# Attention scores from two float32r parts of queries and keys instead of three bf16 parts

## The chip, the cores and the metric

The kernel runs on one core of a Trainium2 chip. The metric is the device time of one execution, in microseconds (us). Engines are called as in the profile: PE is TensorE (PEld its weight loads), DVE is VectorE, ACT is ScalarE, POOL is GpSimd, SP is SyncE, which here issues transfers.

## The reference

A small language-model block over 32 sequences ("batches" in the kernel) of 256 tokens with 128 features:

```python
h = tok(x)                                  # embedding row, grouped causal convolution of 2 taps, relu
h = h + attn(_layernorm(h), Wq, Wk, Wv, rel_pos_bias)
h = h + ffn(_layernorm(h), gate_weight, w1, w2)

# attn: 8 heads of 16 features
scores = jnp.einsum('bhid,bhjd->bhij', q, k) * scale + bias[None]
attn = jax.nn.softmax(scores, axis=-1)
out = jnp.einsum('bhij,bhjd->bhid', attn, v)

# ffn: top 2 of 16 experts; an expert's output is made from the mean of its hidden rows
h = jax.nn.silu(jnp.einsum('td,efd->tef', x, w1))
h_mean = jnp.einsum('tef,te->ef', h, mask) / counts
y_mean = jnp.einsum('ef,edf->ed', h_mean, w2)
out = jnp.einsum('tk,tkd->td', routing_w, y_mean[top_idx])
```

All inputs and outputs are float32. The choice of experts depends on the attention's output, so the scores are needed to nearly full float32 accuracy.

## The kernel before, in words

One core goes through the 32 batches in a software pipeline that is written out by hand: every engine runs a list of steps, and in step s it works on several batches at different stages (`at(3)` is batch s + 3, `at(-2)` is batch s - 2). Steps -6 to 3 are written out, then a hardware loop takes four steps a turn, six turns on TensorE, ScalarE and GpSimd, five on VectorE and SyncE, and the last steps are written out again. The order inside a step is fixed by the source text of each engine's `step` function, and engines meet through counting semaphores. After the batches a second stage treats the routed rows, expert by expert.

For batch s + 3, a step makes queries and keys for all 8 heads as one 128 x 512 result in PSUM (two float32 matmuls, L1245), and then splits each number x into three bf16 parts whose sum is nearly x:

- part 0: ScalarE casts the result (L860, semaphore `part1_done`);
- the rest: VectorE subtracts part 0 from the result (L1014, `rest_done`), 128 x 512 float32 in SBUF;
- part 1: ScalarE casts the rest (L888, `part2_done`), late in its step, after the fourth `center`;
- part 2: GpSimd subtracts part 1 from the rest (L767, `split_pool`), behind `rstd` of batch s + 4 (L760).

Then SyncE copies the parts inside SBUF (L678), into a stack in which the 16 features of a head stand once for each pair of parts that is to be multiplied. `TERMS` lists six pairs, so the stack has 6 x 16 = 96 rows, and 12 transfers of 64 KB fill it (six pairs, a query and a key side). Two stacks alternate. The transfers wait for `split_pool` and for the last scores matmul of the batch that used that stack two batches ago. One more semaphore, `stacked`, tells TensorE that they have landed. In step s TensorE multiplies the stack of batch s + 1, one head at a time, two matmuls a head of 96 rows, 128 query columns and 256 key columns (L1139). All heads of a batch lie side by side in the same 96 rows.

VectorE reads each half of a head's scores once, adds the position bias and takes the row maximum (L975). TensorE turns the scores over (L1153), ScalarE takes the exponential (L832), TensorE multiplies with the values (L1176). `score(h)` on TensorE may only start when VectorE has emptied head h - 2. Also in a step: VectorE normalises rows (`xn`, L1043, which waits for GpSimd's `rstd`), chooses the experts of batch s - 2 (L337 to L360) and computes where batch s - 3 is to be scattered (`slot_i`, L397). GpSimd then issues the four scatters of that batch (L749), and behind them L757, L760 and L767. The other work on SyncE's queue in a step is the load of the tokens (L662) and of a piece of the expert weights (L668).

Buffers: `arena` is 32 KB a partition, needed whole only at the end for the weights `w2`. During the batches it holds the two stacks, the bias and the two buffers of the rest.

## Time and profile before

| | |
|---|---|
| Median of 3 runs | 717.46 us (716.33 to 718.56) |
| Profiled execution, first to last instruction | 717.1 us, 0.4 below the median |
| PE busy, by modelled ends | 606.2 us, 4522 matmul records |
| DVE busy | 526.4 us |
| ACT busy | 469.8 us |
| POOL busy | 296.0 us |
| Chain that ended last: PE, DVE, issue, POOL | 47%, 21%, 15%, 10% |
| Granted TensorE clock, mean | 0.960 |

The batches take roughly the first 520 us and the experts the rest. "Busy" is the sum of an engine's instruction times; for PE the ends are modelled, so that its share is no measure of how full it is. The chain of waits is followed back from the last instruction, at each point to whatever released it. A number in square brackets behind a row of the timeline is the time for which the engine stood idle in front of it, and who ended that. A float32 matmul that is no transpose shows as two records (two passes), a bf16 matmul or a transpose as one.

### The profile page before, as it was taken

Reading aid. Unit: us, or ns where it says so; the run is one execution under the profiler, and the core shown is the slowest. Engines: PE = TensorE matmul, PEld = TensorE weight load, DVE = VectorE, ACT = ScalarE, POOL = GpSimd, SP = SyncE. Lnnn points to the kernel's source line nnn. Section 1 sums busy time; section 2 is a strip of 40 time slices with the busy share of each in tenths; the row PEclk is TensorE's granted clock in tenths of the full one; section 3 lists DMA queues with packets and bytes.
Section 4 is the critical chain, followed back from the end, with each engine's and each line's share of the span. In section 5 each row is a group of like instructions: output and inputs, shape, how many; then the busy total and the mean of one; then the engine's idle time right before and its main releaser. Section 6 shows DMA issues by size and latency. Waiting matters only on the chain.

```text
span 717.1 us, 18308 instructions
## 1 busy us (share of the span) xinstructions
PE 606.2 (85%) x4522; PEld 403.7 (56%) x4523; DVE 526.4 (73%) x2379; ACT 469.8 (66%) x1107; POOL 296.0 (41%) x508
## 2 busy tenths in 40 slices
PE   3879988888887888888778888899629999999947
PEld 2647766565675666667556666666414444444423
DVE  4367887877886886887688887888485777777775
ACT  1338877766775866677676777678816777777700
POOL 4222355554554545455455555555647730000000
PEclk9989999999998999999999999999958999999979
DMA  2443343232433233233223333231036642222108
GB/s 56 144 110 87 77 104 100 77 95 66 100 95 84 79 83 94 74 94 98 72 76 92 92 92 84 66 82 45 30 102 167 164 113 67 68 67 69 33 1 234
DMA packets 109138, 63.37 MB, mean 88 GB/s; under 512 B 14326, under 2 KB 105987, under 8 KB 109083
## 3 DMA queue, kind: packets, MB, share of 16 engines
q1 hardware_dynamic: 100594, 49.61, 27.0%
q0 software_dynamic: 6176, 12.66, 6.0%
q10 hardware_dynamic: 2313, 0.53, 0.4%
q14 instruction: 41, 0.34, 0.2%
q8 instruction: 14, 0.23, 0.1%
HBM read 23.87 MB, written 13.71 MB: 52 GB/s over the span
## 4 chain that ended last, share of the span: by engine, by line
PE 47%; DVE 21%; issue 15%; POOL 10%; DMA 2%; ACT 2%; DVEq 1%; ACTq 1%; SPq 0%; POOLq 0%
PE ps_score L598 9%; PE ps_turn L598 9%; POOL expert_rows L749 5%; DVE scored L975 5%; PE ps_turn L1153 5%; PE ps_score L1139 5%; PE ps_val L1176 4%; PE bank_b L1245 4%; POOL rstd L760 3%; PE bank_a L1201 2%; DVE xn L1043 2%; DVE largest_at L345 1%; DVE row_max L975 1%; DMA bias_t<-in_L_attn_rel_pos_bias 1%; DVE o_norm L1059 1%
## 5 line engine op out<-in xcount | busy, mean ns | idle before, releaser
L975 DVE CUSTOM_DVE_ANT_0 scored<-ps_score,arena 128x256 f32<-128x256 f32 x512 | 202.8, 414 | 39.2 <-PE ps_score L1139 21.0
L832 ACT ACTIVATE probs<-ps_turn 128x512 f32<-128x512 f32 x256 | 152.5, 601 | 94.7 <-PE ps_turn L1153 76.1
L749 POOL DMA_INDIRECT expert_rows<-xn,slot_i x128 | 127.6, 997 | 100.6 <-DVE slot_i L397 69.6
L1153 PE MATMUL ps_turn<-ident,scored 128*128 128x128 f32 x1024 | 157.8, 277 | 0.7 <-ACT probs L832 0.6
L1139 PE MATMUL ps_score<-arena 96*128 96x256 bf16 x512 | 101.3, 280 | 46.4 <-DVE row_max L975 40.7
L533 DVE TENSOR_TENSOR scored<-scored,probs 128x512 f32 x144 | 99.7, 692 | 44.8 <-ACT probs L450 44.6
L1153 PEld LDWEIGHTS ps_turn<-ident,scored 128*128 128x128 f32 x1024 | 121.1, 143 | 7.9 <-ACT probs L832 1.4
L824 ACT ACTIVATE scored<-scored,minus_max 128x256 f32<-128x256 f32 x256 | 115.4, 504 | 0.0
L1139 PEld LDWEIGHTS ps_score<-arena 96*128 96x128 bf16 x512 | 38.5, 99 | 80.2 <-DVE row_max L975 58.6
L598 PE MATMUL ps_score<-w1T,probs 128*128 x144 | 73.8, 608 | 0.2 <-issue 0.2
L598 PE MATMUL ps_turn<-w1T,probs 128*128 x144 | 72.6, 600 | 0.0
L1176 PE MATMUL ps_val<-probs,v_op 128*32 128x256 f32 x1024 | 70.2, 392 | 0.0
L450 ACT ACTIVATE probs<-ps_score 128x512 f32<-128x512 f32 x72 | 43.0, 598 | 17.0 <-PE ps_score L598 14.8
L450 ACT ACTIVATE probs<-ps_turn 128x512 f32<-128x512 f32 x72 | 43.0, 597 | 16.6 <-PE ps_turn L598 16.6
L767 POOL TENSOR_TENSOR qk_part<-arena,qk_part 128x512 bf16<-128x512 f32 x32 | 37.2, 1163 | 29.5 <-ACT qk_part L888 29.5
L1161 PE MATMUL ps_turn<-maxT,minus_sel 128*128 128x512 bf16 x128 | 49.3, 385 | 0.0
L1043 DVE TENSOR_SCALAR xn<-hres,moments,rstd 128x128 f32 (+1 forms) x64 | 20.9, 369 | 34.4 <-POOL rstd L760 34.1
L1014 DVE TENSOR_TENSOR arena<-bank_b,qk_part 128x512 f32<-128x512 f32 x32 | 22.1, 692 | 28.4 <-ACT qk_part L860 26.6
L975 DVE DVE_READ_ACCUMULATOR2_ANT row_max<- 128x1 f32 x512 | 42.5, 83 | 0.0
L1176 PEld LDWEIGHTS ps_val<-probs,v_op 128*32 128x32 f32 x1024 | 27.0, 110 | 27.4 <-issue 15.6
L432 POOL DMA_DIRECT2D arena<-in_L_ffn_w x64 | 31.9, 498 | 17.9 <-DVE gates L513 6.2
L1245 PE MATMUL bank_b<-xnT,wqkT 128*128 128x256 f32 x128 | 37.6, 421 | 1.2 <-ACT xnT L853 1.2
(219 smaller groups left out, 996.3 us busy)
## 6 DMA issues: line engine op xcount, KB each, us to landing
arena<-qk_part SPq DMA_DIRECT2D x384, 64.0 KB
probs<-expert_rows SPq DMA_DIRECT2D x72, 64.0 KB, 1.8
xnT<-expert_rows SPq DMA_DIRECT2D x72, 64.0 KB, 1.8
tok<-in_x SPq DMA_DIRECT2D x32, 128.0 KB
w_in<-in_L_ffn_w SPq DMA_DIRECT2D x32, 128.0 KB, 3.5
arena<-in_L_ffn_w POOLq DMA_DIRECT2D x64, 64.0 KB, 2.2
out<-hres SPq DMA_DIRECT2D x16, 256.0 KB, 2.7
expert_rows<-xn,slot_i POOLq DMA_INDIRECT x128
```

Source lines behind the costliest of these rows:

```text
L450: act.activation(hidden[u % 2], up_ps[u % 4][:, :], ACT.Silu).then_inc(S["silu_done"], 1)
L533: v.tensor_tensor(here, here, hidden[u % 2], ALU.add).then_inc(S["summed"], 1)
L598: pe.matmul(up_ps[u % 4][:, :], blockT[u % 4], w1T[:, bass.ds(at, F)], start=True, stop=True).then_inc(S["up_mm"], 1)
L749: g.indirect_dma_start(expert_rows[0:ZERO_ROW, :], bass.IndirectOffsetOnAxis(slot_i[b.par][:, c:c + 1], 0), xn2[b.par][:, t, :], None).the ...
L824: ins = act.activation(part, part, ACT.Identity, bias=minus_max[b.par][:, t, h - CENTERED_FROM:h - CENTERED_FROM + 1])
L832: act.activation(probs[:, h, :], ps_turn[h % 2][:, :], ACT.Exp).then_inc(S["exp_done"], 1)
L975: v.tensor_tensor_reduce(scored[:, b.par, h, t * T:(t + 1) * T], ps_score[h % 2][:, t * T:(t + 1) * T], bias[:, h, u:u + T], 1.0, LOW, ALU ...
L1139: mm = pe.matmul(ps_score[h % 2][:, t * T:(t + 1) * T], st[:, 0, h, t * P:(t + 1) * P], st[:, 1, h, :], start=True, stop=True)
L1153: mm = pe.matmul(bank[:, j * T + t * P:j * T + (t + 1) * P], scored[:, b.par, h, t * T + j * P:t * T + (j + 1) * P], ident[:, :], start=(j ...
L1161: mm = pe.matmul(bank[:, :].rearrange("p (j t) -> p j t", j=NT), minus_sel[:, h, :], maxT[b.par][:, :].unsqueeze(1).broadcast_to([P, NT, T ...
L1176: mm = pe.matmul(ps_val[VW * q:VW * (q + 1), group * T:(group + 1) * T], v_op[b.quarter][:, j, h, :], probs[:, h, j * T:(j + 1) * T], star ...
L1245: mm = pe.matmul(qk_ps[:, side * T:(side + 1) * T], wqkT[:, side, :], xnT[b.par][:, :], start=True, stop=True)
```

## The change

Queries and keys are split into two parts of the type float32r in place of three of bf16. ScalarE writes part 0 straight from PSUM as float32r, VectorE subtracts it and writes the difference as part 1. The steps L888 on ScalarE and L767 on GpSimd are gone, and SyncE waits for `rest_done`, VectorE's subtraction. Four products of parts are left, so a head takes 64 rows of the stack. Even heads stand in rows 0 to 63, odd heads in rows 64 to 127; the columns of the query and key weights are permuted once at the start to make the parts come out in that order. SyncE issues 16 transfers a batch, each from 64 partitions with 1 KB each (16 partitions with 4 KB each at the other end), 64 KB as before. The scores take two matmuls a head, as before, now of 64 rows and of float32r. The stacks have buffers of their own, and `tok`, `xn`, `v_op`, `oT`, `o_norm` and `xn2T` move into the arena.

```diff
-TERMS = [(0, 0), (0, 1), (1, 0), (1, 1), (0, 2), (2, 0)]
+TERMS = [(0, 0), (0, 1), (1, 0), (1, 1)]
 KROWS = len(TERMS) * HD
+SIDES = P // KROWS
...
+        stack = [sb(f"stack{i}", [P, 2, H // SIDES, T], F32R) for i in range(2)]
...
-        qk_part = [sb(f"qk_part{i}", [P, 2, 3, T], BF16) for i in range(2)]
+        qk_part = [sb(f"qk_part{i}", [P, 2, 2, T], F32R) for i in range(2)]
...
-                    sp.wait_ge(S["split_pool"], b.n + 1)
+                    sp.wait_ge(S["rest_done"], b.n + 1)
 
                     wait(sp, S["scores_mm"], H * b.n - H)
-                    for i, (pq, pk) in enumerate(TERMS):
-                        for side, part in ((0, pq), (1, pk)):
-                            sp.dma_start(stack[b.par][i * HD:(i + 1) * HD, side, :, :],
-                                         qk_part[b.par][:, side, part, :]).then_inc(stacked[b.par], 16)
+                    for half in range(SIDES):
+                        for i, (pq, pk) in enumerate(TERMS):
+                            at_row = half * KROWS + i * HD
+                            for side, part in ((0, pq), (1, pk)):
+                                part_rows = qk_part[b.par][half * KROWS:(half + 1) * KROWS, side, part, :]
+                                sp.dma_start(stack[b.par][at_row:at_row + HD, side, :, :].bitcast(F32),
+                                             part_rows.bitcast(F32)).then_inc(stacked[b.par], 16)
...
-                    g.wait_ge(S["part2_done"], b.n + 1)
-                    part = qk_part[b.par]
-                    g.tensor_tensor(part[:, :, 2, :], qk_rest[b.par][:, :, :], part[:, :, 1, :],
-                                    ALU.subtract).then_inc(S["split_pool"], 1)
...
-                    act.wait_ge(S["rest_done"], b.n + 1)
-                    act.copy(qk_part[b.par][:, :, 1, :], qk_rest[b.par][:, :, :]).then_inc(S["part2_done"], 1)
...
-                    v.tensor_tensor(qk_rest[b.par][:, :, :], qk_ps.rearrange("p (s t) -> p s t", s=2),
-                                    qk_part[b.par][:, :, 0, :], ALU.subtract).then_inc(S["rest_done"], 1)
+                    v.tensor_tensor(qk_part[b.par][:, :, 1, :], qk_ps.rearrange("p (s t) -> p s t", s=2),
+                                    qk_part[b.par][:, :, 0, :].bitcast(F32), ALU.subtract).then_inc(S["rest_done"], 1)
...
-                            pe.wait_ge(stacked[b.par], 32 * len(TERMS) * b.half + 32 * len(TERMS))
+                            arriving = 32 * SIDES * len(TERMS)
+                            pe.wait_ge(stacked[b.par], arriving * b.half + arriving)
...
-                        st = stack[b.par]
+                        pair, half = divmod(h, SIDES)
+                        st = stack[b.par][half * KROWS:(half + 1) * KROWS, :, pair, :]
                         for t in range(NT):
-                            mm = pe.matmul(ps_score[h % 2][:, t * T:(t + 1) * T], st[:, 0, h, t * P:(t + 1) * P],
-                                           st[:, 1, h, :], start=True, stop=True)
+                            mm = pe.matmul(ps_score[h % 2][:, t * T:(t + 1) * T], st[:, 0, t * P:(t + 1) * P],
+                                           st[:, 1, :], start=True, stop=True)
```

GpSimd, in the second step of a loop turn, before (ISA rows are waits and register work; `133120x128` is the table of routed rows):

```order
L749 DMA expert_rows<-xn_0,slot_i 133120x128 x4
L755 ISA
L757 TENSOR_SCALAR var_eps<-moments 128x2
L759 ISA
L760 TENSOR_TENSOR rstd<-var_eps,minus_half 128x2
L767 TENSOR_TENSOR qk_part<-arena,qk_part 128x2x256
L772 ISA
L775 ISA
L775 COPY chosen_all<-chosen 128x2x32
L779 ISA
L782 CAST max_parts<-row_max 128x2x8
```

The same place in the changed kernel (its line numbers are other ones: the scatters are L756, `rstd` is L767):

```order
L756 DMA expert_rows<-xn_0,slot_i 133120x128 x4
L762 ISA
L764 TENSOR_SCALAR var_eps<-moments 128x2
L766 ISA
L767 TENSOR_TENSOR rstd<-var_eps,minus_half 128x2
L772 ISA
L775 ISA
L775 COPY chosen_all<-chosen 128x2x32
L779 ISA
L782 CAST max_parts<-row_max 128x2x8
```

The subtraction into `qk_part` behind `rstd` is gone, and nothing else has moved.

SyncE, in the written-out steps at the start, before:

```order
L652 DMA probs<-bias_rows 128x8x384
L662 DMA tok<-in_x 128x256
L668 DMA w_in<-in_L_ffn_w 128x2x128
L678 DMA arena<-qk_part 16x8x256 x12
L662 DMA tok<-in_x 128x256
L668 DMA w_in<-in_L_ffn_w 128x2x128
L678 DMA arena<-qk_part 16x8x256 x12
```

And in the changed kernel, where the tokens go into the arena and the stack is a tile of its own:

```order
L656 DMA probs<-bias_rows 128x8x384
L666 DMA arena<-in_x 128x256
L672 DMA w_in<-in_L_ffn_w 128x2x128
L685 DMA stack<-qk_part 16x4x256 x16
L666 DMA arena<-in_x 128x256
L672 DMA w_in<-in_L_ffn_w 128x2x128
L685 DMA stack<-qk_part 16x4x256 x16
```

Each group of twelve transfers has become one of sixteen with half the columns each, at four bytes a number, and the order around them is the same.

## Rows read from the trace of the kernel before

**Rows 1.** The page: busy us (share of the span) and instructions.
```profile
PE 606.2 (85%) x4522; PEld 403.7 (56%) x4523; DVE 526.4 (73%) x2379; ACT 469.8 (66%) x1107; POOL 296.0 (41%) x508
```

**Rows 2.** The page: chain that ended last, shares of the span by line.
```profile
PE ps_score L598 9%; PE ps_turn L598 9%; POOL expert_rows L749 5%; DVE scored L975 5%; PE ps_turn L1153 5%; PE ps_score L1139 5%; PE ps_val L1176 4%; PE bank_b L1245 4%; POOL rstd L760 3%; PE bank_a L1201 2%; DVE xn L1043 2%; DVE largest_at L345 1%; DVE row_max L975 1%; DMA bias_t<-in_L_attn_rel_pos_bias 1%; DVE o_norm L1059 1%
```

**Rows 3.** Timeline, DVE in the loop: start, us, line, names, count [idle before].
```profile
319.20 0.16 DVE L397 CAST slot_i<-slot_f 128x4 int32<-128x4 f32 x1
...
324.50 0.25 DVE L337 MAX8 largest<-logits 128x8 f32<-128x16 f32 x2
326.22 0.60 DVE L1043 TENSOR_SCALAR xn<-hres,moments,rstd 128x128 f32 x2 [1.48 <-POOL rstd L760]
...
327.37 0.62 DVE L353 TENSOR_TENSOR chosen<-expert_f,largest_at 128x32 f32<-128x32 f32 x2
...
340.85 0.60 DVE L1043 TENSOR_SCALAR xn<-hres,moments,rstd 128x128 f32 x2 [0.27 <-POOL rstd L760]
```

**Rows 4.** Timeline, POOL in the same step.
```profile
320.19 1.09 POOL L749 DMA_INDIRECT expert_rows<-xn,slot_i  x1 [2.11 <-DVE slot_i L397]
...
324.13 0.96 POOL L749 DMA_INDIRECT expert_rows<-xn,slot_i  x1 [0.30 <-issue]
...
326.65 1.19 POOL L767 TENSOR_TENSOR qk_part<-arena,qk_part 128x512 bf16<-128x512 f32 x1 [0.46 <-ACT qk_part L888]
```

**Rows 5.** Timeline, PE: first use of batch 1, and the loop.
```profile
47.19 1.31 PE L1139 MATMUL ps_score<-arena 96*128 96x256 bf16 x4 [0.17 <-DVE row_max L975]
...
320.76 0.39 PE L1139 MATMUL ps_score<-arena 96*128 96x256 bf16 x2
320.99 0.60 PE L1153 MATMUL ps_turn<-ident,scored 128*128 128x128 f32 x4
...
327.51 0.39 PE L1139 MATMUL ps_score<-arena 96*128 96x256 bf16 x2 [1.80 <-DVE row_max L975]
...
329.49 0.20 PE L1314 MATMUL bank_c<-mask,earlier 128*128 128x16 bf16 x1
```

**Rows 6.** Stretch 329.6 to 332.1: busy by engine, granted clock, DMA share, GB/s.
```profile
329.60:332.10 2.50, 2.50 (x16) 2.31 (x16) 2.30 (x16) 0.60 (x1) 0.98 (x4) 0.50 0.42 103
```

**Rows 7.** Timeline, DVE at other places: the start-up, and a later step.
```profile
23.41 0.69 DVE L1014 TENSOR_TENSOR arena<-bank_b,qk_part 128x512 f32<-128x512 f32 x1 [3.94 <-ACT qk_part L860]
...
25.92 1.42 DVE L1043 TENSOR_SCALAR xn<-hres,moments,rstd 128x128 f32<-128x128 f32 x2 [1.14 <-POOL rstd L760]
...
342.00 0.29 DVE L353 TENSOR_TENSOR chosen<-expert_f,largest_at 128x32 f32<-128x32 f32 x2
...
342.73 0.97 DVE L360 TENSOR_TENSOR mask<-chosen 128x32 bf16<-128x32 f32 x1
```

**Rows 8.** Single lines: duration ns min/median/max, first and last start us.
```profile
L353 DVE TENSOR_TENSOR chosen<-expert_f,largest_at x64: 177/185/1181, 82.7 to 524.2; 128x32 f32<-128x32 f32 x64
...
L360 DVE TENSOR_TENSOR mask<-chosen x32: 127/182/973, 83.5 to 524.4; 128x32 bf16<-128x32 f32 x32
```

**Rows 9.** Groups by line and form: busy us, mean ns | idle before.
```profile
L353 DVE TENSOR_TENSOR chosen<-expert_f,largest_at 128x32 f32<-128x32 f32 x64 | 18.2, 324 | 0.1
```

**Rows 10.** Chain of waits in order of time: start, us, what.
```profile
71.05 0.51 ACT qk_part L888
...
318.96 0.87 PE bank_b L1245 x4
319.83 1.00 PE ps_val L1176 x16
```

**Rows 11.** Timeline, SyncE's queue: start-up, and one batch in the loop.
```profile
27.03 8.41 SPq L678 DMA_DIRECT2D arena<-qk_part  x12
...
36.12 0.43 SPq L668 DMA_DIRECT2D w_in<-in_L_ffn_w  x1
...
327.95 7.64 SPq L678 DMA_DIRECT2D arena<-qk_part  x12
```

**Rows 12.** DMA issues: names, queue, count, KB each, us to landing.
```profile
probs<-expert_rows SPq DMA_DIRECT2D x72, 64.0 KB, 1.8
```

More of the change, by code:

```diff
@@ L28 @@
 F32 = mybir.dt.float32
+F32R = mybir.dt.float32r
 BF16 = mybir.dt.bfloat16
@@ L167, in tower_kernel, with in_arena @@
         arena = sb("arena", [P, E * F])
-        stack_cols = 2 * H * T // 2
-        stack = [arena[0:KROWS, i * stack_cols:(i + 1) * stack_cols].bitcast(BF16).rearrange(
-            "p (s h t) -> p s h t", s=2, h=H) for i in range(2)]
-        bias_at, rest_at = 2 * stack_cols, 2 * stack_cols + H * BIASW
-        bias_flat = arena[:, bias_at:rest_at]
-        bias = bias_flat.rearrange("p (h u) -> p h u", h=H)
-        qk_rest = [arena[:, rest_at + i * 2 * T:rest_at + (i + 1) * 2 * T].rearrange(
-            "p (s t) -> p s t", s=2) for i in range(2)]
+        stack = [sb(f"stack{i}", [P, 2, H // SIDES, T], F32R) for i in range(2)]
+        bias_flat = arena[:, 0:H * BIASW]
+        bias = bias_flat.rearrange("p (h u) -> p h u", h=H)
+        arena_used = H * BIASW
+        def in_arena(columns):
+            nonlocal arena_used
+            arena_used += columns
+            assert arena_used <= E * F
+            return arena[:, arena_used - columns:arena_used]
         w2_in_quads = arena[:, :].rearrange("p (a f) -> p a f", a=E)
@@ L179, in tower_kernel @@
         w1T = sb("w1T", [P, E * F])
-        tok = [sb(f"tok{i}", [P, T], I32) for i in range(2)]
+        tok = [in_arena(T).bitcast(I32) for i in range(2)]
         onehot = [sb(f"onehot{i}", [P, 1 + T], BF16) for i in range(2)]
@@ L187, in tower_kernel @@
         rstd = [sb(f"rstd{i}", [P, NT]) for i in range(2)]
-        xn = [sb(f"xn{i}", [P, NT, D]) for i in range(2)]
+        xn = [in_arena(NT * D).rearrange("p (t d) -> p t d", t=NT) for i in range(2)]
         xnT = [sb(f"xnT{i}", [P, T]) for i in range(2)]
-        qk_part = [sb(f"qk_part{i}", [P, 2, 3, T], BF16) for i in range(2)]
-        v_op = [sb(f"v_op{i}", [P, NT, H, VW]) for i in range(4)]
+        qk_part = [sb(f"qk_part{i}", [P, 2, 2, T], F32R) for i in range(2)]
+        v_op = [in_arena(NT * H * VW).rearrange("p (t h w) -> p t h w", t=NT, h=H) for i in range(4)]
         scored = sb("scored", [P, 2, H, NT * T])
@@ L279, in tower_kernel @@
         onehot_done embed_mm relu_done stat_dve rstd_pool xn_done xnT_mm xnT_done w1_mm w1_done qk_mm
-        part1_done rest_done split_pool part2_done v_mm v_done scores_mm scored_dve max_split minus_max_done
+        part1_done rest_done v_mm v_done scores_mm scored_dve max_split minus_max_done
         centered max_mm maxT_done turned_mm exp_done val_mm oT_done o_mm o_chain o_norm_done hres_done
```

14 lines of the change are left out of this document (5 added, 9 removed).

## The prediction

> **What bounds the kernel now.** I read the page first. TensorE is called busy for 606.2 us of 717.1 and VectorE for 526.4 [rows 1], so shares alone point at TensorE; the chain of waits does not, for its lines are spread over four engines [rows 2]. So I took one step of the batch loop, engine by engine. Steps follow each other at 14.63 us (the pair of `xn` normalisations at 326.22 and again at 340.85 [rows 3]), and the reader should follow one circle there. VectorE finishes `slot_i` at 319.36; GpSimd starts the four scatters of L749 at 320.19, runs them one after another until 325.09 [rows 4], then L757 and L760, which makes `rstd`; VectorE, which had finished the top-8 search (L337) at 324.75, stands idle 1.48 us for exactly that and starts `xn` at 326.22; from there to the end of the step it has no idle time, as the second of two `chosen` rows shows none in front [rows 3]. The bound of a loop step is therefore VectorE's work from `xn` to the next `slot_i`, plus the 6.9 us from there to `xn`. TensorE's path through the same step reaches the same meeting point 1.48 us early, in a step at its full clock. In one step of each turn of the loop (four steps, six turns) the margin is only 0.27 us, the idle time ahead of `xn` at 340.85 [rows 3]: there TensorE, after 1.80 us of waiting [rows 5], was granted a clock of 0.50 (1.2 of 2.4 GHz) from 329.6 to 332.1 [rows 6].
>
> **GpSimd's third part goes (L767), 32 times.** It takes 1.16 us and stands behind `rstd`, with nothing due behind it, so GpSimd's own time is worth nothing. Its effect is on VectorE. While it ran from 326.65 to 327.84 [rows 4], the two `chosen` comparisons of L353 took 0.62 us together [rows 3]; in the step where L767 came a little later the same pair took 0.29 us, and the small `mask` addition of L360, which then met it, took 0.97 us [rows 7]. Over the run L353 has a median of 185 ns, a maximum of 1181 [rows 8] and a mean of 324 [rows 9], so 64 x (324 - 185) = 8.9 us are added there, and one L360, whose median is 182 ns [rows 8], adds 0.97 - 0.18 = 0.8. In the start-up L1043 was hit twice, at 25.92, where its pair took 1.42 us in place of 0.60 [rows 3, 7], and once more like it. The 9.7 us of L353 and L360 stand in the part of the circle where VectorE has no idle time: **-9.7 us**.
> The Trainium skill ("SBUF — State Buffer", "SBUF: two separate sides") says the same as a rule: VectorE and GpSimd share one pair of ports, whoever starts first holds it for the whole instruction, and a VectorE operation with two SBUF inputs is held up by a GpSimd one that reads SBUF. The trace agrees: it is the comparisons and the addition, whose inputs are all in SBUF, that were stretched.
>
> **ScalarE's cast goes (L888), 32 times.** In a loop step ScalarE is not on the circle. In the steps before any scatter exists, the chain runs through it and counts 0.51 us at 71.05 [rows 10]. I take three such steps: 3 x 0.5 = **-1.5 us** (nothing if TensorE is there anyway, 2.0 for four).
>
> **The remaining split operations** (L860, L1014) write 4-byte numbers in place of 2-byte ones. They read the same 512 float32 elements of PSUM as now, with as many operations, and I cost them at nothing; at worst each loses a few hundredths of a microsecond ahead of `rest_done`, inside the 1.48 us of the next part's margin.
>
> **SyncE: 16 transfers of 64 KB in place of 12.** Twelve take 7.64 us to issue, 0.637 each [rows 11], so sixteen take 10.2, and with the two loads of a step some 11.4 us against a step of 14.6. They start when head 7 is scored, say at 327.8, would end at 338.0 and land by 339.2 (a 64 KB load on this queue takes 1.8 us from issue [rows 12]). Head 0 of the step after next needs them, one step behind the rank matmuls of 329.49 [rows 5], at 344.2: 5 us hide them. If an issue cost over 0.84 us each the queue would become the bound (a rival below). In the start-up nothing hides them. Batch 0's transfers may start at 24.1 (end of L1014 [rows 7]) in place of 27.03 and, at 0.70 each as now, end at 35.3, as before (35.44 [rows 11]). Then come two loads (about 1.1 us), and batch 1's sixteen run from 36.4 to 46.6 and land at about 47.8. TensorE wanted that batch at 47.19 [rows 5], so +0.6, and the two 0.8 us stalls of L1043 that vanish in front of it win nothing. I take **+1.0 us**; ends: -1.6 (the stalls are won as well) and +3.
>
> **TensorE: 512 matmuls of 64 rows of float32r in place of 96 rows of bf16.** The trace of before has no float32r. The pair of a head now occupies 0.23 us (320.76 to 320.99 [rows 5]), 0.115 a matmul. Nearest rows: one pass of a float32 matmul with 256 columns is 0.87 / 4 = 0.22 us [rows 10], and a whole float32 matmul is two such passes. So per head the change costs 0, 0.2 or 0.64 us. Two float32r parts stand for three bf16 ones, so a part holds more bits than bf16 and fewer than float32, of which one would do; a second pass would have little left to carry. So I take the first, and make the other two rivals. Second, 64 rows may be another division of the array than the full one of the transposes around it. The trace shows column divisions only: 16 passes in four column groups took 1.00 us where four full-width passes of as many columns took 0.87 [rows 10], 0.13 dearer. The 96-row matmuls pay nothing that shows. So d, the extra per head, lies between 0 and 0.13; I take 0.05, nearer to the row that is itself a scores matmul.
> The Trainium skill ("TensorEngine Tiling (Array Packing)", "Key Properties") holds that a change of tiling mode drains the engine, and it lists 64 rows as a mode of its own. By it every head would pay at entry and exit, and d would be at the upper of my ends.
> Where d counts: in a full-clock loop step not at all (five heads from 315.7 to 324 lie inside 1.48 us; the path that starts at head 7 has seven heads and, as it is not shortened by the 0.33, still 1.1 us). In the slow-clock step of each turn TensorE's path becomes the later one: before 14.36 us against 14.63, now 14.36 + 7 x 0.05 = 14.71 against 14.30. So 0.41 of the gain is given back, six times: **+2.5 us**. Outside the loop heads stand in the chain: L1139 has 5% of it [rows 2], 36 us, about 100 heads at 0.33 and their latency, of which three in each of 22 to 25 steps are the hidden ones above; 33 remain, x 0.05 = **+1.7 us**.
>
> **The sum.** -9.7 - 1.5 + 1.0 + 2.5 + 1.7 = -6.0 us on a span of 717.1, so 711.1; the median of the three runs lies 0.4 above that span, hence 711.5. With d = 0 the slow-clock steps give back 0.06 each (14.36 against 14.30), and it is 717.1 - 9.7 - 1.5 + 1.0 + 0.4 + 0.4 = 707.7; with d = 0.13, the slow-clock steps give back 0.97 each (5.8) and the 33 heads 4.3, so 717.4. The likeliest case alone ranges from 704 to 718.
>
> **The rivals.**
> *A float32r matmul streams like a float32 pass* (0.2 a head, d = 0.25). It is one mechanism: seven heads cost 1.75 against the 1.1 us left, so 0.65 more in some 21 full-clock steps (13.7), 6 x 1.81 = 10.9 in the slow-clock ones, and 33 x 0.25 = 8.3. It decides as soon as d is over 0.16. Time: 717.5 - 10.2 + 32.9 = 740; if score 0 and 7 still hide (five heads: 1.25 against 1.48), 13.7 and a part of the rest fall away and it is 724. For it: four-byte operands, all of which pass at half rate here. Against it: only one pass is asked for. Chance 0.13. This is the slower side.
> *It is made as a full float32 matmul, two passes* (0.64 a head, d = 0.69). TensorE's work in a step is 12.8 us now (14.6 less the 1.80 it waits ahead of head 7 [rows 5]); eight heads add 5.5, so a step is 3.7 us longer, in 27 steps +100, and 23 outside, less 10: about 830. Chance 0.04.
> *The stall is not worth its length.* Something else ends VectorE's stretch behind `xn`. For it: TensorE had work from head 7 at 327.51 to the rank matmuls at 329.49 [rows 5], and those do not come earlier with VectorE. Against it: VectorE took no wait there. Then 1.5 + 1 + 4 nearly cancel: 717. Chance 0.12.
> *The SyncE queue is too slow*: at 0.9 us an issue a step needs 15.6 us, +1.0 in each of 27 steps, 717.5 - 10 + 27 = 734. For it: the rows of a transfer are 1 KB and not 512 B, and start at 64 partitions. Against: the 128 KB loads of the same queue issue faster than these (0.43 us [rows 11]). Chance 0.05.
>
> **How the numbers follow.** The likeliest case has 0.66. A measurement of this kernel tells about 0.3%, 2.15 us, from no change, so "same" is 715.3 to 719.6. Of the 0.66, 0.60 lies below 715.3 and 0.06 within; of the third rival 0.04 is faster, 0.07 same, 0.01 slower; the float32 rivals and the queue give 0.20 to slower and 0.02 to same. Faster 0.64, same 0.15, slower 0.21. The range goes from 704 (d = 0 and the start-up stalls won as well: 705, and a little more) to 725, which takes in the cheaper form of the first rival.
>
> **What would show it.** L353 at 185 ns mean and no L360 over 0.2 us; a full-clock step of 14.3 us; the wait of `xn` for `rstd` still there at about 1.1 to 1.4 us; score pairs occupying 0.23 to 0.28 us between their start and that of the next transpose, one record a matmul; sixteen issues in 10.2 us, and batch 1's scores waiting for a transfer near 48 us. I am wrong if the scores come as two records each or 0.2 us dearer a pair, if `xn` waits for nothing, if a step stays at 14.6 although L353 is short, or if scores wait for transfers in the loop.

## The result, and the profile after

The changed kernel takes 729.15 us, the median of 4 runs (728.52 to 731.35), beside 717.25 us for the kernel before on the same chip: a ratio of 1.0166, 95% interval 1.0146 to 1.0186. It is 12 us slower, where 6 us less was forecast, and the time lies above the forecast's upper end of 725. The profiled execution has a span of 727.2 us.

The page of the changed kernel, busy time by engine, answers to [rows 1]; its chain that ended last, by engine and by line, to [rows 2]:

```profile
PE 667.8 (92%) x4522; PEld 433.9 (60%) x4523; DVE 513.7 (71%) x2379; ACT 458.8 (63%) x1075; POOL 258.6 (36%) x476
...
PE 77%; issue 7%; DVE 6%; SPq 3%; POOL 3%; DMA 3%; ACTq 1%; DVEq 0%; ACT 0%; POOLq 0%
PE ps_turn L1151 17%; PE ps_score L1137 13%; PE ps_score L602 9%; PE ps_turn L602 8%; PE ps_val L1174 7%; PE bank_b L1243 4%; PE ps_turn L1159 3%; PE bank_a L1199 3%; SPq L685 3%; POOL expert_rows L756 2%; PE bank_b L1283 2%; DMA bias_t<-in_L_attn_rel_pos_bias 1%; PE bank_a L1297 1%; PE bank_c L1255 1%; PE ps_score L635 1%
...
L1151 PE MATMUL ps_turn<-ident,scored 128*128 128x128 f32 x1024 | 168.3, 288 | 0.6 <-ACT probs L832 0.6
...
L1137 PE MATMUL ps_score<-stack 64*128 64x256 f32 x512 | 129.2, 336 | 4.7 <-DMA stack<-qk_part 3.7
...
L1137 PEld LDWEIGHTS ps_score<-stack 64*128 64x128 f32 x512 | 76.6, 189 | 50.3 <-issue 32.5
```

The scores' share of the chain went from 5% to 13% (L1139, now L1137), that of the transposes behind them from 5% to 17% (L1153, now L1151). VectorE and GpSimd have lost work, as the change meant. More than that was lost again on TensorE, and 77% of the chain now runs through it (47% before).

The loop shows how. This is VectorE's timeline in one step of the changed kernel (start, us, line, operation, count), the rows that answer to [rows 3]:

```profile
333.72 0.58 DVE L1039 TENSOR_SCALAR arena<-hres,moments,rstd 128x128 f32 x2
...
334.85 0.29 DVE L357 TENSOR_TENSOR chosen<-expert_f,largest_at 128x32 f32<-128x32 f32 x2
```

The pair of `chosen` comparisons takes 0.29 us where it took 0.62, and so it is over the whole run (mean of one 186 ns, in place of 324): the stall by GpSimd's third part is gone. But `xn` (L1039, L1043 before) has no idle time ahead of it, where there were 1.48 us: `rstd` is no longer what comes last. TensorE is. From 322 to 336 it is busy without a gap, at its full clock (columns: stretch, length, PE, PEld, DVE, ACT and POOL busy, granted clock, DMA share, GB/s):

```profile
322.00:336.00 14.00, 14.00 (x115) 10.26 (x108) 10.66 (x62) 10.02 (x24) 6.61 (x11) 1.00 0.36 113
336.00:350.00 14.00, 14.00 (x121) 10.07 (x119) 10.68 (x62) 9.69 (x23) 6.85 (x12) 1.00 0.36 113
```

One step is 14.87 us: the scores behind the `w_in` transposes start at 315.97, and again at 330.84. This is TensorE's timeline at that place:

```profile
315.62 0.41 PE L1267 MATMUL bank_a<-ident,w_in 128*128 128x128 f32 x2
315.97 0.50 PE L1137 MATMUL ps_score<-stack 64*128 64x256 f32 x2
316.40 0.66 PE L1151 MATMUL ps_turn<-ident,scored 128*128 128x128 f32 x4
316.89 0.38 PE L1159 MATMUL ps_turn<-maxT,minus_sel 128*128 128x512 bf16 x1
317.11 0.60 PE L1283 MATMUL bank_b<-ident,arena 128*128 128x128 f32 x4
```

And the same place in the kernel before:

```profile
307.30 0.42 PE L1269 MATMUL bank_a<-ident,w_in 128*128 128x128 f32 x2
307.55 0.38 PE L1139 MATMUL ps_score<-arena 96*128 96x256 bf16 x2
307.77 0.60 PE L1153 MATMUL ps_turn<-ident,scored 128*128 128x128 f32 x4
308.21 0.38 PE L1161 MATMUL ps_turn<-maxT,minus_sel 128*128 128x512 bf16 x1
308.42 0.60 PE L1285 MATMUL bank_b<-ident,oT 128*128 128x128 f32 x4
```

Read the starts, not the durations, since the ends are modelled. From the `w_in` transposes to the `bank_b` transposes, one head in between, it was 1.12 us and is 1.49. Call this distance the head block. It is 0.37 us longer, spread over three seams: the scores start 0.35 instead of 0.25 behind the group ahead of them, the transposes 0.43 instead of 0.22 behind the scores, and the next group 0.49 instead of 0.44 behind the transposes. Head 3 stands behind the `ps_val` group, which is made of tiles of 32 columns, and pays less. The scores start 1.00 us behind that group in both kernels, so its first seam is no dearer (after, then before, where the scores are at 320.76 [rows 5]):

```profile
328.00 1.07 PE L1174 MATMUL ps_val<-probs,arena 128*32 128x256 f32 x16
329.00 0.50 PE L1137 MATMUL ps_score<-stack 64*128 64x256 f32 x2
...
330.13 0.52 PE L1255 MATMUL bank_c<-gateT,arena 128*128 128x16 f32 x4
```

```profile
319.76 1.07 PE L1176 MATMUL ps_val<-probs,v_op 128*32 128x256 f32 x16
...
321.65 0.52 PE L1257 MATMUL bank_c<-gateT,xn2T 128*128 128x16 f32 x4
```

From `ps_val` to this group behind its transposes this head takes 2.13 us in place of 1.89, 0.24 more. So 0.37 is the price at the head block and not that of every head.

The steps alone don't say where the time went. The starts of the first, the eighth and the last `xn` pair do, before and after:

```profile
18.60 0.60 DVE L1043 TENSOR_SCALAR xn<-hres,moments,rstd 128x128 f32<-128x128 f32 x2 [1.16 <-POOL rstd L760]
...
95.74 0.60 DVE L1043 TENSOR_SCALAR xn<-hres,moments,rstd 128x128 f32<-128x128 f32 x2 [0.93 <-POOL rstd L760]
...
461.93 0.60 DVE L1043 TENSOR_SCALAR xn<-hres,moments,rstd 128x128 f32<-128x128 f32 x2 [1.48 <-POOL rstd L760]
```

```profile
18.74 0.60 DVE L1039 TENSOR_SCALAR arena<-hres,moments,rstd 128x128 f32<-128x128 f32 x2 [1.16 <-POOL rstd L767]
...
102.57 0.58 DVE L1039 TENSOR_SCALAR arena<-hres,moments,rstd 128x128 f32<-128x128 f32 x2
...
469.63 0.58 DVE L1039 TENSOR_SCALAR arena<-hres,moments,rstd 128x128 f32<-128x128 f32 x2
```

Of the 10.1 us by which the profiled execution is longer, 6.7 lie between the first and the eighth pair (the start-up), 0.9 in the next 24 distances and 2.4 behind the last pair. So the loop is hardly slower than before; it fails to win what the vanished stall should have given. Three steps of a turn take 14.7 to 14.9 us in place of 14.6 to 14.8, and the fourth, which is longer in both kernels, mostly 17.2 in place of 17.6 to 18.2.

### The profile page after: what moved, and what is told of

Same layout as the page of the kernel before. It is cut to its first block, busy times and chain, and to the rows that moved or that the text cites. A ratio compares the mean times of both kernels' runs of the same rounds, so it can differ in the third digit from the quotient of the medians.

```text
span 727.2 us, 18372 instructions
## 1 busy us (share of the span) xinstructions
PE 667.8 (92%) x4522; PEld 433.9 (60%) x4523; DVE 513.7 (71%) x2379; ACT 458.8 (63%) x1075; POOL 258.6 (36%) x476
## 4 chain that ended last, share of the span: by engine, by line
PE 77%; issue 7%; DVE 6%; SPq 3%; POOL 3%; DMA 3%; ACTq 1%; DVEq 0%; ACT 0%; POOLq 0%
PE ps_turn L1151 17%; PE ps_score L1137 13%; PE ps_score L602 9%; PE ps_turn L602 8%; PE ps_val L1174 7%; PE bank_b L1243 4%; PE ps_turn L1159 3%; PE bank_a L1199 3%; SPq L685 3%; POOL expert_rows L756 2%; PE bank_b L1283 2%; DMA bias_t<-in_L_attn_rel_pos_bias 1%; PE bank_a L1297 1%; PE bank_c L1255 1%; PE ps_score L635 1%
## 5 line engine op out<-in xcount | busy, mean ns | idle before, releaser
L1151 PE MATMUL ps_turn<-ident,scored 128*128 128x128 f32 x1024 | 168.3, 288 | 0.6 <-ACT probs L832 0.6
L756 POOL DMA_INDIRECT expert_rows<-xn,slot_i x128 | 127.9, 1000 | 100.0 <-DVE slot_i L401 69.0
L1137 PE MATMUL ps_score<-stack 64*128 64x256 f32 x512 | 129.2, 336 | 4.7 <-DMA stack<-qk_part 3.7
L1151 PEld LDWEIGHTS ps_turn<-ident,scored 128*128 128x128 f32 x1024 | 108.1, 141 | 34.9 <-ACT probs L832 1.1
L1137 PEld LDWEIGHTS ps_score<-stack 64*128 64x128 f32 x512 | 76.6, 189 | 50.3 <-issue 32.5
L1174 PE MATMUL ps_val<-probs,arena 128*32 128x256 f32 x1024 | 68.5, 385 | 0.0
L1010 DVE TENSOR_TENSOR qk_part<-bank_b,qk_part 128x512 fp32r<-128x512 f32 x32 | 22.1, 692 | 52.9 <-ACT qk_part L860 33.9
L454 ACT ACTIVATE probs<-ps_score 128x512 f32<-128x512 f32 x72 | 43.0, 597 | 17.0 <-PE ps_score L602 14.8
L454 ACT ACTIVATE probs<-ps_turn 128x512 f32<-128x512 f32 x72 | 43.0, 597 | 15.7 <-PE ps_turn L602 15.7
L1174 PEld LDWEIGHTS ps_val<-probs,arena 128*32 128x32 f32 x1024 | 26.8, 109 | 26.4 <-ACT probs L832 13.5
L436 POOL DMA_DIRECT2D arena<-in_L_ffn_w x64 | 31.9, 498 | 17.9 <-DVE gates L517 6.1
L775 POOL CAST chosen_all<-chosen 128x64 f32 (+1 forms) x32 | 7.6, 239 | 83.3 <-DVE mask L364 83.3
L602 PEld LDWEIGHTS ps_score<-w1T,probs 128*128 128x128 f32 x144 | 22.2, 195 | 21.2 <-issue 21.2
```

What stands on the lines that cost most here:

```text
L454: act.activation(hidden[u % 2], up_ps[u % 4][:, :], ACT.Silu).then_inc(S["silu_done"], 1)
L602: pe.matmul(up_ps[u % 4][:, :], blockT[u % 4], w1T[:, bass.ds(at, F)], start=True, stop=True).then_inc(S["up_mm"], 1)
L756: g.indirect_dma_start(expert_rows[0:ZERO_ROW, :], bass.IndirectOffsetOnAxis(slot_i[b.par][:, c:c + 1], 0), xn2[b.par][:, t, :], None).the ...
L1137: mm = pe.matmul(ps_score[h % 2][:, t * T:(t + 1) * T], st[:, 0, t * P:(t + 1) * P], st[:, 1, :], start=True, stop=True)
L1151: mm = pe.matmul(bank[:, j * T + t * P:j * T + (t + 1) * P], scored[:, b.par, h, t * T + j * P:t * T + (j + 1) * P], ident[:, :], start=(j ...
L1174: mm = pe.matmul(ps_val[VW * q:VW * (q + 1), group * T:(group + 1) * T], v_op[b.quarter][:, j, h, :], probs[:, h, j * T:(j + 1) * T], star ...
```

## The experiments

The question is what makes a head 0.37 us dearer. Theory A: the height of 64 rows. Rival B: the type, float32r. Each was then changed alone. The table puts together what was measured (the kernel before took 717.1 to 717.5 in each session). "Step" is the usual distance of two `xn` pairs in the second half of the loop, "margin" the idle time ahead of `xn` in such a step. The last three columns divide the profiled execution by the starts of the `xn` pairs: from the first to the eighth, from there to the last (24 distances), and from the last to the end.

| Kernel | Time, us | Head block | Step | Margin | 1st to 8th | 8th to last | Behind |
|---|---|---|---|---|---|---|---|
| before | 717.25 | 1.12 | 14.7 | 1.3 to 1.5 | 77.1 | 366.2 | 255.2 |
| after (float32r, 64 rows) | 729.15 | 1.49 | 14.9 | 0 | 83.8 | 367.1 | 257.6 |
| `bf16_64` | 713.69 | 1.37 | 14.4 | 0.2 to 0.4 | 80.1 | 360.1 | 253.9 |
| `f32r_128` | 708.23 | 1.15 | 14.3 | 1.1 | 77.1 | 356.1 | 254.0 |
| `f32r_pad` | 710.24 | 1.14 | 14.3 | 1.1 | 78.3 | 356.6 | 255.2 |
| `bf16_96z` | 703.99 | 1.13 | 14.3 | 1.5 | 72.4 | 357.3 | 253.8 |
| `no_third` | 703.00 | 1.13 | 14.3 | 1.5 | 73.1 | 357.7 | 253.2 |
| `n128` | 770.83 | 1.65 | 16.1 | 0 | 89.2 | 400.7 | 260.6 |
| `pad_n128` | 720.89 | 1.33 | 14.4 | 0 | 83.5 | 360.3 | 256.5 |
| `bf16_64_n128` | 714.42 | 1.38 | 14.4 | 0.2 to 0.4 | 79.8 | 358.7 | 254.6 |
| `stall` | 737.65 | 1.14 | 15.2 to 15.7 | 0 to 1.2 | 80.1 | 381.3 | 255.2 |

**The type alone.** `bf16_64` is the changed kernel with bf16 parts; the low bits of the second part are lost, and a transfer moves 32 KB.

```diff
-        stack = [sb(f"stack{i}", [P, 2, H // SIDES, T], F32R) for i in range(2)]
+        stack = [sb(f"stack{i}", [P, 2, H // SIDES, T], BF16) for i in range(2)]
...
-        qk_part = [sb(f"qk_part{i}", [P, 2, 2, T], F32R) for i in range(2)]
+        qk_part = [sb(f"qk_part{i}", [P, 2, 2, T], BF16) for i in range(2)]
```

> The changed kernel with both parts and the stack in bf16 (the low bits of the second part are lost): still 64 rows a head in two halves, 512 matmuls, 16 transfers a batch, now of 32 KB. Theory A (the cost is the division of the array: 64 rows do not let the next weights be loaded beside the running matmul): the time from a scores pair to the next transpose stays well over 0.23 us, 0.33 to 0.43, and the kernel stays above 717. Theory B (the cost is the type float32r, whose weights are not loaded ahead): the pair is back at 0.22 to 0.25 us, a loop step at about 14.3 us and the kernel at 705 to 710, because VectorE's stalls of 9.7 us are gone.

Measured 713.69 us, 0.9945 of before (0.9928 to 0.9961). Its timeline at the head block:

```profile
307.44 0.42 PE L1267 MATMUL bank_a<-ident,w_in 128*128 128x128 f32 x2
307.78 0.39 PE L1137 MATMUL ps_score<-stack 64*128 64x256 bf16 x2
308.10 0.66 PE L1151 MATMUL ps_turn<-ident,scored 128*128 128x128 f32 x4
308.60 0.38 PE L1159 MATMUL ps_turn<-maxT,minus_sel 128*128 128x512 bf16 x1
308.81 0.60 PE L1283 MATMUL bank_b<-ident,arena 128*128 128x128 f32 x4
```

All three seams are longer than before (0.34, 0.32 and 0.50 against 0.25, 0.22 and 0.44), with the old type. So at this place 64 rows alone cost 0.25 us a head, and the type the other 0.12 in this form. Behind the `ps_val` group, where the first seam is again 1.00, they cost 0.14. Neither theory had this time: A asked for over 717, B for 705 to 710.

**The height alone.** `f32r_128` feeds all 128 rows to the changed kernel's matmuls, so two heads are summed in a score.

```diff
-                        st = stack[b.par][half * KROWS:(half + 1) * KROWS, :, pair, :]
+                        st = stack[b.par][:, :, pair, :]
```

> The changed kernel in which every scores matmul takes all 128 rows of the stack, so that two heads are summed in each: the computation is changed, the number of matmuls and columns is not. Theory A (64-row division): the pair falls back to 0.22 to 0.25 us and the kernel to 705 to 712. Theory B (float32r weights): the pair stays at 0.43 us and the kernel at 727 to 731. If both count, something between, and the two runs split the 0.36 us a head.

Measured 708.23 us, 0.9879 (0.9862 to 0.9895): float32r, with twice the rows and the same sixteen transfers, is 21 us faster than the changed kernel. The head block is 1.15 us, and the margin is back at 1.1 us. The time is theory A's. From the scores to the transposes it is 0.33 us, less than the 0.44 that two passes at the rate of a float32 pass would need [rows 10], and the scores start 0.17 behind the group ahead, where it was 0.25 before. Its score group on the page, beside which the changed kernel's 336 ns stands:

```profile
L1137 PE MATMUL ps_score<-stack 128*128 128x256 f32 x512 | 127.7, 332 | 40.2 <-DVE row_max L971 35.0
```

The mean duration of a matmul is nearly the same (332 and 336 ns); only the starts around it tell the kernels apart.

**Full height with the right result.** `f32r_pad` gives each head its own columns in the query stack, with zeros in the 64 rows of the other half, so that a key stack shared by two heads does no harm.

```diff
-        stack = [sb(f"stack{i}", [P, 2, H // SIDES, T], F32R) for i in range(2)]
+        stack_q = [sb(f"stack_q{i}", [P, H, T], F32R) for i in range(2)]
+        stack_k = [sb(f"stack_k{i}", [P, H // SIDES, T], F32R) for i in range(2)]
...
+                    unused = stack_q[i].rearrange("p (r g) t -> p g r t", g=SIDES)[
+                        half * KROWS:(half + 1) * KROWS, 1 - half, :, :]
+                    v.memset(unused.bitcast(F32), 0.0).then_inc(S["const_dve"], 1)
...
+                            mm = pe.matmul(ps_score[h % 2][:, t * T:(t + 1) * T],
+                                           stack_q[b.par][:, h, t * P:(t + 1) * P],
+                                           stack_k[b.par][:, pair, :], start=True, stop=True)
```

> The changed kernel with the same float32r parts and the same sixteen transfers, but every score matmul is 128 rows high: each head has its own columns in the query stack, with zeros in the 64 rows of the other half, and the key stack is shared by an even and an odd head. Theory A (the division of TensorE into 64 rows makes the weight load of each score matmul visible and slows the step): a pair of score matmuls costs what it does in the run with both halves summed, the centre pair waits over 1 us again ahead of VectorE's step, about 708 us (704 to 713), faster than both kernels. Rival B (the sum of two heads in the earlier run changed the data, and the data made it fast): 725 to 730. Rival C (float32r data is what costs): 722 or more.

Measured 710.24 us (708.79 to 710.87), 0.9892 (0.9869 to 0.9915): faster than both kernels, and with the whole computation. Its timeline at the head block:

```profile
318.24 0.41 PE L1279 MATMUL bank_a<-ident,w_in 128*128 128x128 f32 x2
318.41 0.49 PE L1148 MATMUL ps_score<-stack_k,stack_q 128*128 128x256 f32 x2
318.73 0.60 PE L1163 MATMUL ps_turn<-ident,scored 128*128 128x128 f32 x4
319.17 0.38 PE L1171 MATMUL ps_turn<-maxT,minus_sel 128*128 128x512 bf16 x1
319.38 0.60 PE L1295 MATMUL bank_b<-ident,arena 128*128 128x128 f32 x4
```

The block is 1.14 us, 0.02 over before. The scores start 0.08 earlier behind the group ahead, and the transposes 0.10 later behind the scores. The data of two heads was not what made `f32r_128` fast. Theory A is borne out, in the time and in the 1.1 us of margin.

**96 rows, two bf16 parts.** `bf16_96z` has all eight heads side by side, four terms (64 rows) and 32 rows of zeros under them; the low bits are lost here too.

```diff
+SROWS = 96
...
-        stack = [sb(f"stack{i}", [P, 2, H // SIDES, T], F32R) for i in range(2)]
+        stack = [sb(f"stack{i}", [SROWS, 2, H, T], BF16) for i in range(2)]
...
+                v.memset(stack[i][KROWS:SROWS, :, :, :], 0.0).then_inc(S["const_dve"], 1)
...
-                        st = stack[b.par][half * KROWS:(half + 1) * KROWS, :, pair, :]
+                        st = stack[b.par][:, :, h, :]
```

> Two bf16 parts, four terms (64 rows) and 32 rows of zeros under them, so 96-row matmuls, all heads side by side, eight transfers of 64 KB a batch; neither GpSimd's second subtraction nor ScalarE's cast. The low bits below two bf16 parts are lost. Theory A: it has what the kernel before has on TensorE and none of the stall, so it lies where the kernel before without the third part lies, 703 us (700 to 706). Rival: height does not matter and it stays where the 64-row bf16 run was, 714.

Measured 703.99 us, 0.9808 (0.9786 to 0.9830), as theory A had it, with a head block of 1.13 in place of the 1.37 of `bf16_64`. The whole time is 9.7 us less than that of `bf16_64`, but it is no clean measure of the height: the parts move in eight transfers in place of sixteen, and 7.7 us of the difference lie in the start-up, where transfers count.

**What in 64 rows costs: each matmul, or each visit?** Three kernels cut each score matmul into two of 128 key columns, so that there are 1024 matmuls and weight loads and the same columns in all. `n128` does it to the changed kernel, `pad_n128` to `f32r_pad` and `bf16_64_n128` to `bf16_64`.

```diff
-                            mm = pe.matmul(ps_score[h % 2][:, t * T:(t + 1) * T], st[:, 0, t * P:(t + 1) * P],
-                                           st[:, 1, :], start=True, stop=True)
+                            for c in range(2):
+                                mm = pe.matmul(ps_score[h % 2][:, t * T + c * P:t * T + (c + 1) * P],
+                                               st[:, 0, t * P:(t + 1) * P], st[:, 1, c * P:(c + 1) * P],
+                                               start=(c == 0), stop=True, skip_group_check=True)
```

> The changed kernel with each scores matmul cut into two of 128 key columns. If float32r streams at half rate and weights are hidden, a head's four matmuls occupy 4 x 0.107 = 0.43 us, as now, and the kernel stays at 729. If it streams at full rate and each weight load of 0.107 us stands in front, they occupy 4 x 0.16 = 0.64 us, 0.21 a head more, and since TensorE is the bound of 8 x 27 heads the kernel is 45 us slower, about 774. Much more than that, 0.85 us a head or over 800 us, would mean that float32r is slower for narrow matmuls.

> The float32r kernel with full-height, zero-padded score matmuls, each of them cut into two matmuls of 128 key columns: 512 more matmuls and 512 more weight loads, the same columns in all. In the 64-row kernel the same cut cost 41.6 us, 0.08 a matmul. Theory A1 (a 64-row matmul cannot hide its weight load, a full-height one can): little of it here, start of scores to start of transposes stays near 0.32 us a head, 710 to 714. Theory A2 (the float32r load of 0.19 us is what shows whenever the matmul is short, at any height): 0.08 x 512 = 41 us less what the 1.1 us of cover in some 27 steps takes (30 at most), so 721 to 735, and the start-to-start distance grows to 0.48.

> The bf16 kernel with 64-row score matmuls (two bf16 parts, so the low bits are lost), cut in the same way into 128 key columns. Its weight loads show as 0.09 us where the float32r ones show as 0.19. Theory A1 (64 rows lays the load bare, so the price goes with the length of the load): half of 0.08 for each of 512 more matmuls, 21 us less the 0.3 us of cover in 27 steps (8 at most), so 726 to 735. Theory A2 (only float32r pays): 714 to 717. A third way, a fixed price of each 64-row matmul whatever its type: 713.7 + 41 less the cover, 746 to 755.

Measured 770.83 us (1.0766, 1.0731 to 1.0801), 720.89 (1.0033, 1.0014 to 1.0053) and 714.42 (0.9956, 0.9941 to 0.9970). The score rows of the three, in this order:

```profile
305.20 0.66 PE L1138 MATMUL ps_score<-stack 64*128 64x128 f32 x4
305.79 0.65 PE L1153 MATMUL ps_turn<-ident,scored 128*128 128x128 f32 x4
```

```profile
312.94 0.64 PE L1149 MATMUL ps_score<-stack_k,stack_q 128*128 128x128 f32 x4
313.41 0.62 PE L1165 MATMUL ps_turn<-ident,scored 128*128 128x128 f32 x4
```

```profile
308.28 0.39 PE L1138 MATMUL ps_score<-stack 64*128 64x128 bf16 x4
308.61 0.66 PE L1153 MATMUL ps_turn<-ident,scored 128*128 128x128 f32 x4
```

With float32r the two added matmuls cost 0.16 us at 64 rows (0.43 to 0.59) and 0.15 at full height (0.32 to 0.47), some 0.08 each. With bf16 at 64 rows they cost 0.01 (0.32 to 0.33). So there are two prices. The first belongs to the height and to each visit, however many matmuls it has: 0.25 us a head at the head block. The second belongs to the type and to each added matmul of half the length, 0.08 us, at both heights; the weight loads take 193 ns in `pad_n128`, where those of `bf16_64_n128` take 95:

```profile
L1149 PEld LDWEIGHTS ps_score<-stack_k,stack_q 128*128 128x128 f32 x1024 | 135.8, 193 | 31.8 <-issue 16.1
```

```profile
L1138 PEld LDWEIGHTS ps_score<-stack 64*128 64x128 bf16 x1024 | 57.0, 95 | 58.6 <-issue 26.8
```

That the added matmuls wait for these longer loads is the likely reading, and not shown: a float32r matmul that streams slower at 128 columns than at 256 would give the same starts.

`n128` came near the second case of its expectation, 774 us with the weight loads in front. The expectations of the other two had the height wrong. Their first theory, that 64 rows lay the weight load bare, needed a bf16 run of 726 to 735; it was 714. The second, that only float32r pays, held for the matmuls, but says nothing of the 0.25. `pad_n128` ended at the lower end of the second theory's range (ten runs, 715.91 to 722.11), though its steady step hardly grew (14.4). Its margin went from 1.1 us to nothing, as eight heads at 0.15 do, and of the 10.2 us between the two profiled executions 5.2 were lost in the start-up and most of the rest in the one longer step of each turn (18.3 to 18.4 us, where `f32r_pad` has 17.1 to 17.9).

That the price of the height is paid where the engine passes from full height to half and back is what the seams show. It is no matter of which half: the next head, from the other 64 rows, has the same starts (317.64, 318.07, 318.56 and 318.78 in the changed kernel). The Trainium skill ("TensorEngine Tiling (Array Packing)", "Key Properties") has changing the tiling mode drain the engine; by that rule a head pays at entry and exit and not per matmul. The cut bf16 kernel agrees (1.38 us with four matmuls, 1.37 with two), and so does the head behind `ps_val`, whose 128x32 tiles lie on the other side of a seam in every kernel. The Trainium skill ("TensorE: Matmul & The Clock Gate", "Weight-path perf modes — Fast Weight Load (FWL) and DoubleRow") has a faster weight load for inputs that are not float32; the loads of 95 and 193 ns agree, if float32r counts as float32 there.

**Was the stall worth its length?** `no_third` is the kernel before without L767: the last two of its six terms use the second part once more, so the third is left out of the result.

```diff
-TERMS = [(0, 0), (0, 1), (1, 0), (1, 1), (0, 2), (2, 0)]
+TERMS = [(0, 0), (0, 1), (1, 0), (1, 1), (0, 1), (1, 0)]
...
-                    g.tensor_tensor(part[:, :, 2, :], qk_rest[b.par][:, :, :], part[:, :, 1, :],
-                                    ALU.subtract).then_inc(S["split_pool"], 1)
```

> The kernel before without GpSimd's third part: the subtraction is left out, the products that used it take part 1 in its place (six terms, 96 rows, 12 transfers as before), and SyncE waits for ScalarE's part 1. Theory: VectorE's stalls are worth their full length on the path, L353 has a mean of 185 ns, and the kernel is 8 to 11 us faster than before, 706.5 to 709.5. Rival: TensorE or another wait takes their place, and it is 0 to 4 us faster.

Measured 703.00 us, 0.9796 (0.9773 to 0.9819), 14.5 us less than before and 3.5 below the lower end expected, with the step and the comparisons as in this row of its page of groups and these of its timeline:

```profile
L353 DVE TENSOR_TENSOR chosen<-expert_f,largest_at 128x32 f32<-128x32 f32 x64 | 9.2, 185 | 0.1
```

```profile
331.83 0.60 DVE L1040 TENSOR_SCALAR xn<-hres,moments,rstd 128x128 f32 x2 [1.46 <-POOL rstd L760]
332.98 0.29 DVE L353 TENSOR_TENSOR chosen<-expert_f,largest_at 128x32 f32<-128x32 f32 x2
```

The rival of 0 to 4 us falls. Of the 14.6 us between the profiled executions, 8.5 lie in the 24 distances from the eighth `xn` pair to the last and 2.0 behind it, so the stall was worth about its 9.7 us. The other 4.1 lie in the start-up (73.1 in place of 77.1 us), where a third part less also shortens the split.

The opposite was tried as well. `stall` is `f32r_128` with a GpSimd subtraction of 128x512 put behind `rstd`, into a tile that nothing reads (two heads are summed, as there).

```diff
+                    g.wait_ge(S["split_late"], b.n + 1)
+                    part = qk_part[b.par]
+                    g.tensor_tensor(idle_op[:, :, :], part[:, :, 0, :].bitcast(F32), part[:, :, 1, :].bitcast(F32),
+                                    ALU.subtract).then_inc(S["idle_done"], 1)
```

> The float32r run with 128-row matmuls (two heads summed), and a GpSimd subtraction of 128x512 into a spare tile put behind ScalarE's and VectorE's work on the second part and behind rstd, which is the place that the third part had in the kernel before. Its result is not used. Theory: it stalls VectorE as before, by 1 to 1.3 us at the 35 us or so of every batch on the path, less where VectorE is waiting anyway: 708 + 8 to 14 = 716 to 722. Rival: the stall was worth little and the gain of the run without a third part came from having one part less in the chain to the stack: 708 to 710.

Measured 737.65 us, 1.0287 (1.0263 to 1.0312), 29.4 us over `f32r_128`, where 8 to 14 were expected. GpSimd's and VectorE's rows in one step:

```profile
323.40 1.25 POOL L775 TENSOR_TENSOR arena<-qk_part 128x512 bf16<-128x512 f32 x1
```

```profile
323.46 1.54 DVE L1049 TENSOR_SCALAR arena<-hres,moments,rstd 128x128 f32 x2 [1.09 <-POOL rstd L768]
```

The subtraction had nothing left to wait for, started 0.06 us ahead of `xn`, and held that pair for 1.54 us in place of 0.60. `xn` has one tensor in SBUF and numbers per row as inputs, so the stretch is not confined to operations with two tensors, as the prediction read the trace. Over the run the 64 `xn` operations take 48.0 us and not 19.2, so 28.8 us were added, and the kernel became 29.4 us longer. That the two agree so well is in part chance. In the start-up 4.9 were added and 2.9 show; in the 24 steps behind it about 23 were added and 25.1 show, and TensorE's mean granted clock is lower (0.944, 0.964 in `f32r_128`). Still, in the loop a stall on VectorE's stretch behind `rstd` is worth about its length, and where the GpSimd operation starts decides which instruction pays it. The expectation took L767 for its measure, which added 9.7 us in the whole run to smaller operations; this one met the longest pair of the stretch in nearly every step.

## Why the prediction was wrong

*What held.* With full height the rest of the sum comes out: for d = 0 the prediction had 707.7 us, and `f32r_128`, with d at 0.03, measured 708.23.

*GpSimd's third part, -9.7 us:* right in mechanism and about right in size (`no_third`: -8.5 in the loop, -2.0 behind it, and 4.1 more in the start-up). The rival that the stall is not worth its length falls.

*ScalarE's cast and the remaining split operations, -1.5 and 0:* not measured apart. `no_third` keeps the cast and is at 703.00, `bf16_96z` does without, has fewer transfers, and is at 703.99, so no gain of the cast shows.

*SyncE, +1.0 us:* the queue is as forecast. In the loop sixteen issues take 10.12 us, and no scores wait for them. This is the queue in the start-up, beside [rows 11]:

```profile
24.28 10.93 SPq L685 DMA_DIRECT2D stack<-qk_part  x16
...
36.37 10.10 SPq L685 DMA_DIRECT2D stack<-qk_part  x16
```

and TensorE's first use of batches 0 and 1:

```profile
37.11 0.50 PE L1137 MATMUL ps_score<-stack 64*128 64x256 f32 x4 [2.57 <-DMA stack<-qk_part]
...
48.28 0.87 PE L1137 MATMUL ps_score<-stack 64*128 64x256 f32 x4 [1.13 <-DMA stack<-qk_part]
```

Batch 1 waited for its transfer near 48 us, 1.1 us later than [rows 5], where 0.6 was expected. `f32r_128` carries the same sixteen transfers, and its first eight `xn` pairs span 77.1 us, as in the kernel before. So the two terms of the start-up, -1.5 for the cast and +1.0 here, came to 0 together. Without a third part twelve transfers need 73.1 us (`no_third`) and eight 72.4 (`bf16_96z`); most likely the sixteen give these 4 us back, but no run changes their number alone. The changed kernel's 83.8 us in the same stretch are 6.7 more, and they come with the 64 rows, as `f32r_128` differs in the height alone. Part of them may be the clock: from 30 to 60 us TensorE was granted 0.91, 0.50 and 0.73 in stretches of 10 us, in `f32r_128` 0.89, 0.67 and 0.93, which is 3.5 us of full-speed time less (an estimate). Both kernels had waited for the first transfer just before the clock fell to 0.50, so why it stayed there longer in the one stays open.

*TensorE, the step that failed.* It is the term d, the extra per head. It was bounded at 0 and 0.13 us and taken at 0.05; it is 0.37 at the head block and 0.24 behind `ps_val`. The bound of 0.13 came from a column division of the array, where all passes had the full height, and was read as an upper bound for a division of the rows. No group of the trace before has 64 rows, so the bound had no row behind it; the price of entry and exit was named and then held to that bound. In the runs the height alone costs 0.25 (`bf16_64`). The type was put at 0 because one pass would do. That speaks against two passes, not for a pass as fast as bf16: the nearest row for one pass was 0.2 a head dearer. The streaming is in fact not slower at 256 columns, which the prediction could not know. But in the 64-row visit the type costs 0.12 more, and its weight loads are longer, 189 ns in place of the 94 of `bf16_64`.

With d at 0.37 the prediction's own working gives the right side, but not the size. Its seven heads against 1.1 us would lengthen a full-clock step by 1.5 us, and its whole sum would come to about 766. The step is 14.87 where `no_third` has 14.31, so 0.56 over. TensorE waited 1.79 us ahead of one head in that step of `no_third` and no longer waits, so the eight heads add about 2.3 us together, 0.29 each. The changed kernel differs from `f32r_128` in the height alone, and there the 21.2 us between the profiled executions are 6.7 in the start-up, 10.9 in the 24 distances and 3.6 behind. The prediction's 33 heads outside the loop would be 12 us at 0.37, near the 10.3 measured; its loop would be 47. So beside d, its count of heads against the margin was too dear.

*The slow-clock step* is gone from the loop of the changed kernel, where TensorE no longer waits: from 175 to 475 us the granted clock is 1.00 throughout. The price of 2.5 us for it was an answer to a question that the larger d made idle.

*The rival of the half-rate float32r stream* named the side and nearly the time (724 to 740, chance 0.13), for another reason, and that is luck. There is one record a matmul, and at full height a head costs 0.02 more, not 0.25. The rivals put all that is extra on the streaming, none on the seams. The range ended at 725 for the same reason.

*Left open:* why float32r costs 0.12 us a head at 64 rows and 0.02 at full height. The starts fit a first weight load that hides behind the group ahead at full height (0.17 us from that group to the scores) and not at 64 rows (0.35); no run tells this from another cause, nor whether the 0.08 us of an added matmul is its weight load or its narrower stream. Whether two heads in succession would share one entry and exit wasn't tried either.

## What to carry to other kernels

Keep small matmuls between full-height ones at 96 or 128 rows, with rows of zeros if need be. Here the added rows cost no time (96 against 64 in bf16, 128 against 64 in float32r), and a change of height did, by each visit. When an operation changes its tile shape, the price stands between its neighbours' starts, so bound it from the engine's seams, not from its own stream. If no row holds such a seam, say so, and give that case a price and a chance of its own. A wait removed on one engine is worth its length only up to the margin of the engine that arrives next: here 1.48 us, which the eight heads of a step used up and overran by 0.56. And compare the start-up, the loop and the end apart: here 6.7 of the 10.1 us stood ahead of the eighth `xn` pair.

## What the runs showed of the hardware that was not expected

- A pair of 64-row matmuls between 128-row ones cost 0.25 us more than a 96-row pair, in bf16, and four of half the length cost the same as two (0.33 and 0.32 us). Behind a group of 128x32 tiles the pair cost 0.14 us more.
- Rows of zeros took no time: float32r with all 128 rows is 19 us faster than with 64 (710.24 and 729.15).
- A float32r matmul of 256 columns goes in one pass, but its weight load takes 189 to 199 ns against 94 to 99 for bf16, and each matmul added at the same total of columns costs 0.08 us where it costs 0.01 or less in bf16.
- A GpSimd subtraction of 1.25 us that starts just ahead of VectorE's pair of normalisations stretches it from 0.60 to 1.54 us, and in the loop about all of it reaches the end time.
